# Mixer scores in rounded operands of 72 contracted rows, with B and C transposed behind the gates

**Profile.** How to read it: one execution, slowest core, us unless ns; L and a number is a source line. 1 busy time by engine, 2 the same in 40 slices (tenths; PEclk the granted TensorE clock), 3 DMA queues, 4 the chain that set the end, 5 groups by cost and what they waited for, 6 DMA issues and landing times. The chain is left out here.

```text
span 3673.3 us, 64981 instructions
## 1 busy us (share of the span) xinstructions
PE 3174.4 (86%) x17496; PEld 2602.3 (71%) x17496; DVE 2188.7 (60%) x6880; ACT 1133.6 (31%) x3219; POOL 1878.3 (51%) x2517
## 2 busy tenths in 40 slices
PE   8966616999999999999986988898299999999998
PEld 8962215767676767676665888887188888888887
DVE  1124467878777777778652666666255555555554
ACT  0003313444343434344334555554011111111111
POOL 1004333666565656556442677777635445535544
PEclk9985557999999999999997999999599999999999
DMA  7655510001010101000003333332334344433333
GB/s 254 238 180 159 149 33 13 26 24 27 24 26 23 26 23 26 23 26 26 25 20 78 93 94 94 92 95 74 101 66 70 63 72 77 71 59 65 65 62 46
DMA packets 215626, 257.98 MB, mean 70 GB/s; under 512 B 44626, under 2 KB 192115, under 8 KB 214323
## 3 DMA queue, kind: packets, MB, share of 16 engines
q1 hardware_dynamic: 114241, 113.95, 11.7%
q0 software_dynamic: 51200, 64.02, 10.7%
q10 hardware_dynamic: 49937, 77.23, 6.0%
HBM read 116.77 MB, written 140.41 MB: 70 GB/s over the span
## 5 line engine op out<-in xcount | busy, mean ns | idle before, releaser
L1729 POOL DMA_INDIRECT out_rows<-ex_ans,ex_token x256 | 398.7, 1557 | 498.5 <-DVE ex_ans L1821 387.3
L1775 ACT ACTIVATE ex_sil<-ex_bank 128x512 f32<-128x512 f32 x256 | 153.2, 598 | 873.3 <-PE ex_bank L1848 873.3
L1860 PE MATMUL ex_bank<-ex_w,ex_ht 128*128 128x192 f32 x2048 | 342.9, 326 | 0.0
L1860 PEld LDWEIGHTS ex_bank<-ex_w,ex_ht 128*128 128x128 f32 x2048 | 336.0, 190 | 4.9
L1794 DVE TENSOR_TENSOR ex_ht<-ex_sil,ex_bank 128x512 f32<-128x512 f32 x256 | 174.5, 684 | 206.4 <-ACT ex_sil L1775 206.4
L727 POOL TENSOR_TENSOR mx_rn<-mx_rs,mx_half 120x12 f32<-120x12 f32 x112 | 283.4, 2530 | 21.2 <-POOL mx_rs L724 21.2
L992 DVE SCALAR_TENSOR_TENSOR mx_cv<-mx_vb,mx_cw,mx_cv 128x120 f32<-128x120 f32 x1008 | 290.4, 341 | 0.9
L1362 POOL DMA_INDIRECT slots<-ff_z,ff_sidx x224 | 227.0, 1013 | 92.7 <-issue 75.5
L1576 PE MATMUL ff_bank<-ff_w,ff_gt 128*120 128x192 f32 x1344 | 226.7, 329 | 0.0
L1576 PEld LDWEIGHTS ff_bank<-ff_w,ff_gt 128*120 128x120 f32 x1344 | 220.7, 185 | 0.3 <-ACT ff_gt L1403 0.2
L1848 PE MATMUL ex_bank<-ex_zt_low_rest,ex_w_head 128*128 128x512 f32 x512 | 208.1, 406 | 7.5 <-issue 7.5
(11 more groups left out here) (251 smaller groups left out, 7643.4 us busy)
## 6 DMA issues: line engine op xcount, KB each, us to landing
slots<-tk_empty ACTq DMA_DIRECT2D x8, 4224.0 KB, 14.2
ex_z<-slots SPq DMA_DIRECT2D x64, 528.0 KB, 4.3
nm_h<-h_rows SPq DMA_DIRECT2D x28, 360.0 KB, 4.2
x_rows<-nm_x ACTq DMA_DIRECT2D x28, 360.0 KB, 4.8
x_t<-nm_xts ACTq DMA_DIRECT2D x28, 360.0 KB, 5.2
mx_xts<-x_t SPq DMA_DIRECT2D x112, 90.0 KB, 2.4
mx_xin<-x_rows SPq DMA_DIRECT2D x112, 90.0 KB, 1.9
x_rows<-mx_x ACTq DMA_DIRECT2D x112, 90.0 KB, 1.8
```

The lines of the kernel that those rows point to most:

```text
L1729: eng.indirect_dma_start(out=out[:, :], out_offset=IndirectOffsetOnAxis(ap=token[:, p, j:j + 1], axis=0), in_=ans[:, p, j, :], in_offset=N ...
L1775: eng.activation(sil[:, f % 2, :], bank[2 + 2 * (f % 2)][:, :], ACT.Silu).then_inc(e["silu"], 1)
L1860: ins = eng.matmul(o, ht[:, p, f, 128 * j:128 * j + 128], w2[:, px, f, :], start=(f == 0), stop=(f == NH - 1))
```

**Old kernel.**

| what | value |
|---|---|
| median of the timed runs | 3680.66 us |
| profiled execution, its time | 3675.12 us |
| its span | 3673.3 us |
| whole span, busy: TensorE, VectorE (DVE), ScalarE (ACT), GpSimd (POOL) | 86%, 60%, 31%, 51% |
| 600 to 1800 us (mixer turns), busy: the same | 1123.2, 906.8, 502.5, 713.0 of 1200 us |
| granted TensorE clock there | 0.97 |
| preparation of the mixer, first memset to first step of a chunk | 469.0 to 514.6 us |
| in it, each of two reciprocals of 96x840 on DVE | 5.40 us |
| in it, the memset of 96x4080 on DVE | 3.46 us |
| GpSimd's products of 120x48 (L741), mean of one | 0.52 us (C), 0.30 us (B) |

**Computes.**

```python
def _mixer(x, w_in, conv_w, w_bc, D_skip, w_out):
    gate, vraw, params = jnp.split(x @ w_in, [D_INNER, 2 * D_INNER], axis=-1)
    v = jax.nn.silu(conv(vraw, conv_w))            # 4 taps, each channel for itself
    bc = (v @ w_bc).reshape(Bsz, T, N_HEADS, 2, D_STATE)   # 6 heads, 8 states
    Bm, Cm = _l2norm(bc[..., 0, :]), _l2norm(bc[..., 1, :])
    p = params.reshape(Bsz, T, N_HEADS, 2)
    A, dt = jax.nn.softplus(p[..., 0]), jax.nn.sigmoid(p[..., 1])
    S = 1.0 / (1.0 + dt * dt * A)
    u = v.reshape(Bsz, T, N_HEADS, D_HEAD)

    def step(carry, inp):
        z, xs = carry
        z = s * (z - d * a * xs + d * (Bt[..., :, None] * ut[..., None, :]))
        xs = xs + d * z
        return (z, xs), jnp.einsum('bhn,bhnp->bhp', Ct, xs)
    ...
    return ((y + D_skip * u) * jax.nn.silu(gate)).reshape(Bsz, T, D_INNER) @ w_out
```

**Patch.** Normalised B and C are split on GpSimd (`terms_of`) into a rounded part and the rest, in three terms for each of two groups of three heads. The terms are transposed in four pieces of 72 rows (three terms of 24), and the scores are one rounded matmul for each group, contracted over the 72 rows. On TensorE, values goes ahead of scores, and gates ahead of turned. The weighted C is transposed on its own, into another bank, and copied by ScalarE ahead of the masked copies. Several double buffers become single. The step factors of the first two chunks (240 columns) are computed first, and those of the other five in the first turns; three memsets move; a weight scaling counts on another semaphore. In the tokenizer only one semaphore is replaced by another.

```diff
-        head_col = sb("head_col", [H * NS, H])
+        head_mask = sb("head_mask", [3 * HS, 3])
...
+        tmp_all = sg[0:SEQ, :, :].rearrange("t k n -> t (k n)")[:, 0:TP]
+        early, late = slice(0, 2 * L), slice(2 * L, TP)
+        sq = sb("sq", [L, EP])
         rs = sb("rs", [L, 2, 2 * H])
         rn = sb("rn", [L, 2, 2 * H])
-        bcn = sb("bcn", [L, 2, EP])
+        bcn = sb("bcn", [L, EP])
         br = sb("br", [L, 2, EP])
-        cr = sb("cr", [L, 2, EP])
+        cr = sb("cr", [L, EP])
         tb = sb("tb", [EP, 2, EP])
-        bt = sb("bt", [H * NS, L])
-        cm = sb("cm", [H * NS, H, L])
-        crt = sb("crt", [EP, 2, L])
+        terms = sb("terms", [L, 2, 2, 3, HS], F32R)
+        bt = sb("bt", [3 * HS, 2, L], F32R)
+        cm = sb("cm", [3 * HS, 2, 3, L], F32R)
+        crt = sb("crt", [EP, L])
...
-                eng.memset(kern[:, 1, :, :], 0.0).then_inc(s_mem, 1)
-                eng.wait_ge(s_mem, 5)
+                eng.wait_ge(s_mem, 4)
...
+                def terms_of(ci, b, p, i):
+
+                    k = ci * B + b
+                    eng.wait_ge(e["bcn"], done(k))
+                    eng.wait_ge(e["tr"], done(k - 1))
+                    settle(eng, sp.settled)
+                    for v, heads in enumerate((slice(0, 3, 2), slice(0, 2))):
+                        src = bcn[:, H * NS * v:H * NS * (v + 1)].rearrange("t (g n) -> t g n", g=2)
+                        for g in range(2):
+                            ins = eng.tensor_copy(terms[:, v, g, heads, :], src[:, g, :].unsqueeze(1).to_broadcast([L, 2, HS]))
+                    ins.then_inc(e["rlink"], 1)
+                    eng.wait_ge(e["rlink"], done(2 * k + 1))
+                    settle(eng, sp.settled)
+                    for v, n in enumerate((1, 2)):
+                        src = bcn[:, H * NS * v:H * NS * (v + 1)].rearrange("t (g n) -> t g n", g=2)
+                        ins = eng.tensor_tensor(terms[:, v, :, n, :], src, terms[:, v, :, 0, :].bitcast(F32), ALU.subtract)
+                    ins.then_inc(e["terms"], 1)
...
                 def weighted(ci, b, p, i):
 
                     k = ci * B + b
                     eng.wait_ge(e["bcn"], done(k))
                     eng.wait_ge(s_coef, ci + 1)
-                    eng.wait_ge(e["tr"], done(k - 2))
+                    eng.wait_ge(e["crt_mm"], done(k - 1))
                     eng.wait_ge(e["stmm"], done(k - 2))
                     settle(eng, sp.settled)
-                    for dst, off, q0, name in ((cr, H * NS, 0, "cr"), (br, 0, 2, "br")):
-                        src = bcn[:, p, off:off + H * NS].rearrange("t (h n) -> t h n", h=H)
+                    for dst, off, q0, name in ((cr[:, :], H * NS, 0, "cr"), (br[:, p, :], 0, 2, "br")):
+                        src = bcn[:, off:off + H * NS].rearrange("t (h n) -> t h n", h=H)
                         for j in range(2):
                             w = coef[:, bass.ds(ci % 2, 1), q0 + j, :].rearrange("t o (h b) -> t (o h) b", h=H)[:, :, bass.ds(b, 1)]
-                            ins = eng.tensor_tensor(dst[:, p, :].rearrange("t (h j n) -> t h j n", h=H, j=2)[:, :, j, :],
+                            ins = eng.tensor_tensor(dst.rearrange("t (h j n) -> t h j n", h=H, j=2)[:, :, j, :],
                                                     src, w.to_broadcast([L, H, NS]), ALU.mult)
...
-                eng.wait_ge(s_prep, 14)
+                eng.wait_ge(s_prep, 15)
                 settle(eng, sp.settled)
                 local_start(0)
-                mixer_turns(eng, in_order((None, own_rows), (2, step), (2, norms), (2, weighted), (2, skipped), (0, halos), (None, units)),
+                eng.memset(kern[:, 1, :, :], 0.0).then_inc(s_mem, 1)
+                mixer_turns(eng, in_order((None, own_rows), (2, step), (2, norms), (2, terms_of), (2, weighted), (2, skipped), (0, halos), (None, units)),
...
-                eng.wait_ge(s_prep, 4)
-                eng.activation(tmp_all, tmp_all, ACT.Exp, scale=-1.0).then_inc(s_alink, 1)
-                eng.wait_ge(s_alink, 1)
-                eng.activation(tmp_all, tmp_all, ACT.Ln, bias=1.0).then_inc(s_alink, 1)
-                eng.activation(d_all[:, 0:TP], d_all[:, 0:TP], ACT.Exp, scale=-1.0).then_inc(s_alink, 1)
+                for n, cols in enumerate((early, late)):
+                    eng.wait_ge(s_prep, 6 + n)
+                    eng.activation(tmp_all[:, cols], tmp_all[:, cols], ACT.Exp, scale=-1.0).then_inc(s_alink, 1)
+                    eng.activation(d_all[:, cols], d_all[:, cols], ACT.Exp, scale=-1.0).then_inc(s_alink, 1)
+                    eng.wait_ge(s_alink, 3 * n + 2)
+                    eng.activation(tmp_all[:, cols], tmp_all[:, cols], ACT.Ln, bias=1.0).then_inc(s_alink, 1)
...
                 def masked(ci, b, p, i):
 
                     k = ci * B + b
                     eng.wait_ge(e["tr"], done(k))
                     eng.wait_ge(e["smm"], done(k - 1))
-                    eng.activation(bt[:, :], b_bc[0:H * NS, 128:128 + L], ACT.Copy)
-                    for h in range(H):
-                        ins = eng.activation(cm[:, h, :], b_bc[0:H * NS, 128 + L:128 + 2 * L], ACT.Copy, scale=head_col[:, h:h + 1])
+                    eng.activation(bt[:, :, :].rearrange("q g t -> q (g t)"), b_bc[0:3 * HS, 0:2 * L], ACT.Copy)
+                    for g in range(2):
+                        for h in range(3):
+                            ins = eng.activation(cm[:, g, h, :], b_bc[0:3 * HS, (2 + g) * L:(3 + g) * L], ACT.Copy, scale=head_mask[:, h:h + 1])
                     ins.then_inc(e["cm"], 1)
 
                 def unit_c(ci, b, p, i):
                     k = ci * B + b
-                    eng.wait_ge(e["ymm"], done(k - 2))
-                    eng.activation(crt[:, p, :], b_bc[0:EP, 128 + 2 * L:128 + 3 * L], ACT.Copy).then_inc(e["crt"], 1)
+                    eng.wait_ge(e["ymm"], done(k - 1))
+                    eng.wait_ge(e["crt_mm"], done(k))
+                    eng.activation(crt[:, :], b_u[0:EP, DI:DI + L], ACT.Copy).then_inc(e["crt"], 1)
...
-                mixer_turns(eng, in_order((2, squares), (2, inputs), (1, silu), (2, masked), (2, unit_c), (0, values),
+                mixer_turns(eng, in_order((2, squares), (2, inputs), (1, silu), (2, unit_c), (2, masked), (0, values),
...
                 link(eng.memset(xh[:, :, :, :, :], 0.0))
                 link(eng.memset(xinit[:, :, 1:2], 1.0))
+                eng.wait_ge(s_par, 16 * 2 * H)
+
+                def factors(cols, part):
+
+                    sv, dv, nv, tv = s_all[:, cols], d_all[:, cols], n_all[:, cols], tmp_all[:, cols]
+                    if part == 0:
+                        return eng.scalar_tensor_tensor(nv, sv, 0.0, tv, ALU.max, ALU.add)
+                    if part == 1:
+                        return eng.tensor_scalar(dv, dv, 1.0, None, ALU.add)
+                    if part == 2:
+                        return eng.reciprocal(dv, dv)
+                    if part == 3:
+                        return eng.tensor_tensor(nv, nv, dv, ALU.mult)
+                    if part == 4:
+                        return eng.tensor_tensor(tv, nv, dv, ALU.mult)
+                    if part == 5:
+                        return eng.tensor_scalar(tv, tv, 1.0, None, ALU.add)
+                    if part == 6:
+                        return eng.reciprocal(sv, tv)
+                    return eng.scalar_tensor_tensor(nv, nv, -1.0, sv, ALU.mult, ALU.mult)
+
+                for cols in (early, late):
+                    link(eng.scalar_tensor_tensor(tmp_all[:, cols], s_all[:, cols], -1.0, s_all[:, cols], ALU.mult, ALU.max))
+                eng.wait_ge(s_alink, 3)
+                for part in range(8):
+                    link(factors(early, part))
+
+                def late_factors(n):
+                    if n == 0:
+                        eng.wait_ge(s_alink, 6)
+                    if n < 8:
+                        eng.wait_ge(s_prep, 15 + n)
+                        factors(late, n).then_inc(s_prep, 1)
...
                     other(3, new_state)
+                    if tile(0) is None and kernel is not None:
+                        late_factors(2 * kernel[1] + kernel[2])
...
                 def turned(ci, b, p, i):
                     k = ci * B + b
-                    eng.wait_ge(e["bcn"], done(k))
+                    eng.wait_ge(e["terms"], done(k))
+                    eng.wait_ge(e["u"], done(k))
+                    settle(eng, sp.settled)
+                    for v in range(2):
+                        for g in range(2):
+                            at = (2 * v + g) * L
+                            mm = eng.transpose(b_bc[0:3 * HS, at:at + L], terms[:, v, g, :, :].bitcast(F32).rearrange("t n q -> t (n q)"), ident[0:L, 0:L])
+                    mm.then_inc(e["tr"], 1)
                     eng.wait_ge(e["cr"], done(k))
-                    settle(eng, sp.settled)
-                    for j in range(2):
```

(80 more changed lines are left out.)

**After the run.** Slower: a run takes 6.0% more time than it did.

The changed kernel takes 3900.3 us (median of 4 runs, 3890.5 to 3908.9) against 3683.1 us (3675.9 to 3689.6) in the same comparison: ratio 1.060, 95% interval 1.058 to 1.063, slower by 217 us. The profiled execution spans 3900.4 us, with a mean granted clock of 0.895 against 0.912.

What follows compares the result with a forecast made beforehand. The prediction took a loop through TensorE's projection, the transposes and ScalarE's copies to set each turn. About +1.75 us a turn times 112 gave +195 us, preparation -12 us; allowing for overlap, +155 us: 3835 us, range 3765 to 3895.

Steps and rivals of the forecast that it cites:

- The loop: Mixer turn: projection, everything up to the transposes, about 2.75 us of ScalarE, next projection; claimed to set the turn, not TensorE alone.
- TensorE's clock: TensorE at the projection: claimed only to lose 0.5 us of work a turn and wait instead; no clock change priced.
- the gates: TensorE's gates, put ahead of the transposes and so into the loop: +1.46 us a turn.
- GpSimd's split: Six GpSimd operations, about 2.2 us, before the transposes; hidden by the gates in short turns, +0.3 us on average.
- The kernel product: Scores behind values leave the product, 0.97 us after them, covered only by the 0.81 us carry-in matmul: +0.4 us.
- The scores: TensorE's four score passes of 1.47 us become two of 360 columns, 0.55 us: -0.92 us a turn.
- The two further transposes: Two transposes added on TensorE inside the loop: +0.38 us a turn.
- ScalarE's copies up to the gated rows: ScalarE's part of the loop: B's copy twice as wide and unit C first, +0.15 us a turn.
- The preparation: Step factors of two chunks first: about 20 us shorter, some 10 us given back in the first turns, -12 us.
- The discount: Whole sum: some of the chain should overlap better than summed, so +155 us taken, against +195 and -12 us.

**Why the direction was right and the loss larger than predicted.**

The change makes the kernel 217 us slower, 3900.3 us against 3683.1 us. The main cause is that the transposes of B and C now start later in every one of the mixer's 112 turns. They stand in a loop through four engines that sets the length of a turn: TensorE projects, makes the scores and the carried state, while VectorE and GpSimd normalise B and C; TensorE transposes them; ScalarE makes the masked copies and then copies out the gated rows that TensorE's next projection waits for. The change shortens the scores in this loop, but puts GpSimd's split ahead of the transposes on the one path (1.22 us a turn), and a wait for the kernel product (0.29 us) and the gates (0.99 us) on the other. Of these 0.99 us, 0.64 us are a fall of TensorE's clock behind the longer wait. A turn went from 11.88 us to 13.99 us. By the runs, this parts as follows, each step from one kernel to the next:

| from, to | us a turn |
|---|---|
| kernel before (11.88), to the changed one in TensorE's old order without the rests of the split (11.48) | -0.40 |
| the whole split on GpSimd: two more casts and two subtractions (12.71) | +1.22 |
| values ahead of scores (13.00) | +0.29 |
| gates ahead of the transposes (13.99) | +0.99 |
| of the last, returned by useless transposes in the wait ahead of the projection (13.34), that is, the clock | 0.64 |

The first four sum to 2.10 us, 2.11 us but for rounding. The parts hang on their order: on the kernel before, the gates alone moved ahead cost 2.40 us a turn, and what the split costs with the gates already ahead of the transposes was not run. The single buffers, the early copy of C and the two further transposes were not run by themselves either; they are within the first step, which is a gain.

**The loop was read rightly.** The prediction said that TensorE, 94% busy, does not alone set a turn, since it waited for the copy of the gated rows in 89 of 101 turns. With the gates moved ahead in the kernel before and nothing else, the kernel took 3968.0 us. A stage of 1.46 us, moved within a list without being changed, cost 287 us. Nothing was added to any engine.

**The step that failed: TensorE's clock had no term in the sum.** The prediction added durations from rows at full clock, and said of TensorE only that it would wait at the projection instead. Before the change the projection's wait was 0.44 us a turn; after it, it is 1.03 us. In the turn looked at, TensorE idles for 1.1 us and the granted clock falls from 1.00 to 0.50 during the projection; over all turns the median pass of the projection went from 326 to 423 ns. Five useless transposes in that wait brought the changed kernel from 3900.3 to 3828.5 us, and the mean clock of the turns from 0.92 to 0.97. Without these 72 us the time would have lain inside the range, whose end was 3895 us. With them taken out, the kernel stands within 7 us of the predicted 3835 us, but this agreement is partly chance, as the next points show. In the kernel before with the gates moved ahead, eight such transposes brought 3968.0 down to 3811.0 us: there the clock was 1.25 us a turn and the gates 1.15 us, not 1.46. On TensorE's clock the Trainium skill ("TensorE: Matmul & The Clock Gate", "What's actually happening") says that half rate is the default and that activity releases it. The two levels agree with this case's rows, 1.00 and 0.50. Of transposes the Trainium skill says, on the same page ("Part 4: PE-mode transpose"), that the full rate does not engage for them. Here, put into the wait between other matmuls, they kept the mean clock at 0.97, and the measurement decides.

**Two terms that were mis-sized: the gates and the split.** The prediction charged +1.46 us for the gates and 0.3 us for GpSimd's split, which it took to be mostly hidden behind them. In the changed kernel the two end within 0.4 us of each other (gates at 1110.76, terms at 1110.39 us), so neither can be taken out alone for its whole price. With the gates moved back behind the transposes, TensorE waited 104.9 us of 1200 for the terms; the kernel took 3788.3 us, a gain of 112 us, and the filled wait puts the clock's part of that at about 72 us. That leaves 0.35 us a turn for the gates themselves. With the whole old order the kernel still took 3762.8 us. Only when the rests of the split were left out as well did it fall to 3629.6 us. In that order the split costs 1.22 us a turn, 137 us, and keeps the kernel slower than before. Clock aside, gates and split together came to 1.57 us a turn, against 1.76 us predicted: the sum was near, with the two parts the wrong way round.

**The kernel product was under-sized.** With the scores behind the values, TensorE waits 69.4 us in 112 turns for the product of scores and step responses, 0.62 us a turn; predicted were 0.4 us. Putting the scores back ahead of the values returned 0.29 us a turn; 42.4 us of the wait stayed, and no run shows why.

**The smaller terms.** The scores went from 170.9 to 65.0 us in 112 turns, 0.95 us a turn, against 0.92 predicted. In TensorE's old order this saving was hidden under the wait for the terms; there it showed in the time only with the short split, at 11.48 us a turn. The two further transposes cost less than the 0.38 us predicted: the group of transposes of B and C went from 42.1 to 64.5 us in 112 turns, 0.20 us a turn. ScalarE's copies up to the gated rows went from 2.60 to 2.73 us in the turns looked at, against +0.15 predicted; the prediction let them start at 1004.31 us, where the trace has 1004.41.

**The preparation** was sized well enough: the first step of the first chunk starts at 489.7 in place of 514.6 us, 25 us earlier, and the first output 8.4 us earlier; predicted were 20 and 12 us.

**The discount had no row.** The terms of the prediction sum to 1.77 us a turn, which it rounded to 1.75 us, or 195 us. With the 12 us of the preparation taken off that is 183 us, and it took 155 us on the thought that some of it would overlap. No row showed that, and the measured loss of 217 us was above the undiscounted sum.

**What to carry to other kernels.**

Before moving a stage of a busy engine, follow what releases its recurring wait back around all engines. A stage beside that loop is hidden, and the same stage inside it can cost most of its length: here 1.15 of 1.46 us in the kernel before, clock aside. Where two paths join at a wait, price both, since removing one returns only the difference: here 0.35 us for the gates, with the split ending just ahead of them. And where a change makes TensorE wait longer than before in each turn, add the passes behind the wait at the lower clock; a run with useless transposes in the wait tells this part from the rest.

**What was not expected of the hardware.**

An idle time of 1.1 us in turns that keep TensorE over 80% busy was followed in some of them by a granted clock of 0.50, and 1.6 us idle by 3.8 us at about half clock. Adding 560 transposes made a kernel 72 us faster, and adding 896 made another about 150 us faster. GpSimd's cast of 48 elements a partition to rounded operands took 1.34 us in a row of four, and two subtractions 0.81 us, so that six operations this small stand for 2.3 us from start to end (1108.05 to 1110.39 us).
